# DLRM tower on one core: the extra gather kept for the first pair only, ids in lines of 32, and the second tile's gram two samples a matmul

## The chip, the cores and the metric

The kernel runs on one core of one Trainium2 chip. The metric is the device time in microseconds (us) of one execution; the median of three runs of the kernel before is 456.46 us.

## The reference

For each of 2048 samples, 32 features are looked up, one row of 128 floats from each of 32 tables. The dot products of every two different features of a sample (496 of them), with 16 dense values, make the 512 inputs of a small network:

```python
e = jnp.stack([tbl_0[ids[:, 0]], ..., tbl_31[ids[:, 31]]], axis=1)   # 2048 x 32 x 128
dot_products = jnp.einsum('bfd,bgd->bfg', e, e)
z = dot_products[:, iu, ju]                                          # upper triangle, 496
h = jnp.concatenate([z, dense_ctx], axis=1)
h = jnp.maximum(h @ W_top1 + b_top1, 0.0)                            # 512 x 512
h = jnp.maximum(h @ W_top2 + b_top2, 0.0)                            # 512 x 256
y = h @ W_top3                                                       # 256 x 1
```

## The kernel before

The samples are cut into 16 tiles of 128, and two tiles make a pair, so there are eight pairs of 256 samples. Pair 0 and the last pair are written out; pairs 1 to 6 run in hardware loops, one on each engine.

**Two ways to a row.** For 19 features the rows are gathered from memory: GpSimd (POOL) issues one indirect DMA for each feature and tile (L333), four features make a chunk, and a pair has ten chunks, five for each tile. TensorE turns each chunk with the identity (`turn`, L365), ScalarE (ACT) moves it into `rows_T` (L616). For 13 features whose tables have 1000 rows, the whole table is held in SBUF, split into a high and a low part (`split_table`, ACT at L710 and VectorE, DVE, at L841). DVE compares the ids with the row numbers (`compare`, L802), which makes one-hot columns, and TensorE multiplies table parts with them (`select`, L393). Features go two a unit: units 0 to 5 have two features and unit 6 has one. A unit takes 4 compares for each feature and half table, that is 16 in all (8 in unit 6), and 32 matmuls (16 in unit 6). One group of four compares fills one of six one-hot slots; a slot is written again only when TensorE has used it (`onehot_used`).

In pair 0 and in the last pair only ten features are selected (units 0 to 4). The three that are left are gathered like the others, by `gather_extra` (L305), which needs row numbers `extra_rows`: ACT issues four DMAs that bring ids element by element into `extra_ids` (L705), and DVE adds an offset (L873). These three instructions are the first of DVE's program; the first compares and table splits stand behind them. The slot of the second tile's extras is that of chunk 1, so POOL waits there until two chunks are turned (L302).

**The gram.** For each tile the products of all features of a sample with each other are made from `rows_T` into `gram_ps`. The first tile's gram (`gram_doubles`, L414) takes two samples a matmul: 64 columns by 64, 128 matmuls, of whose result only the two diagonal blocks are wanted. The second tile's (`gram_singles`, L423) takes one sample a matmul, 32 by 32, 256 matmuls. DVE then transposes the result into `pairs`: after doubles in four instructions, one for each quarter of the partitions (`turn_doubles`, L817), after singles in one over all partitions (`turn_singles`, L825). `merge_pairs` (L832, L836) puts the triangle and the dense values together, TensorE turns the result (`turn_pairs`, L432), and layers 1 to 3 follow (L453, L461, L442).

**Order in a pair.** TensorE runs in each loop step: `turn` 0, `select` 2, `turn` 1 and 2, `select` 3, `turn` 3, `turn_pairs` of the second tile of the pair before, `select` 4, `turn` 4, `select` 5, `turn` 5, `select` 6, layer 1 of the pair before, the first tile's gram, `turn` 6 and 7, `select` 0 of the next pair, `turn` 8 and 9, `select` 1 of the next pair, layer 2, `turn_pairs` of the first tile, the second tile's gram, layer 3. DVE runs in its step `to_first_gram` and `gram0_and_next`:

```python
def to_first_gram(i, o, edge=False):
    turn_singles(i, o - 1)
    compare(i, o, 3, (1,))
    merge_pairs(i, o - 1, 1)
    compare(i, o, 4)
    if not edge:
        compare(i, o, 5)
        compare(i, o, 6)
```

and then compares of the next pair's unit 0 and half of unit 1, the four transposes of the first tile, the rest of unit 1, the merge, unit 2 and half of unit 3. The last of these compares (the second feature of unit 3's first half) needs the slot of the first group of unit 2, so it waits until TensorE has used that.

SyncE (SP) loads tables in order, with ids of a unit between them (`load_id_rows`, L243); unit 2's ids reuse the buffer of unit 0's and wait for its compares. Tables from the seventh on wait until an earlier table's raw buffer has been split (L249).

Of the kernel before, what the change touches and what calls it, by code (L numbers as in the profile page):

```python
# [7 lines left out]
I32 = mybir.dt.int32  # L8
ALU = mybir.AluOpType
ACT = mybir.ActivationFunctionType  # L10

P = 128
# [3 lines left out]
N_SEL = 13  # L16
SEL_ROWS = 1000
# [17 lines left out]
FLEX = 10  # L35
# [43 lines left out]
def dlrm_tower(nc, dense, ids, ids_selected, tables_selected, tables_gathered,  # L79
# [10 lines left out]
    with ExitStack() as ctx:  # L90
        def sb(name, shape, dt=F32):
            return ctx.enter_context(nc.sbuf_tensor(name, shape, dt))
# [4 lines left out]
        def sem(name):  # L97
            return ctx.enter_context(nc.semaphore(name))
# [9 lines left out]
        id_rows = sb("id_rows", [P, 5, PAIR], I32)  # L108
        tile_ids = sb("tile_ids", [P, n_tiles, N_GATH], I32)

        extra_ids = sb("extra_ids", [P, 4, N_EXTRA], I32)
        extra_rows = sb("extra_rows", [P, 4, N_EXTRA], I32)
        dense_sb = sb("dense_sb", [P, n_tiles, N_DENSE])
        ident = sb("ident", [P, P])
# [59 lines left out]
        tile_ids_in = sem("tile_ids_in")  # L174
        chunk_in = [[sem(f"chunk_in{b}_{c}") for c in range(NC)] for b in range(2)]
        extra_ids_in = sem("extra_ids_in")
        extra_rows_ready = sem("extra_rows_ready")
        extra_in = [sem(f"extra_in{t}") for t in range(2)]
        extra_turned = sem("extra_turned")
# [111 lines left out]
        @block.gpsimd  # L291
        def _(pool):
            def gather_extra(p, t):
                edge = 2 * (p > 0) + t
                if t == 0:
                    pool.wait_ge(extra_rows_ready, 1)
                    if p > 0:

                        pool.wait_ge(chunk_turned, 2 * NC * (p - 1) + 9)
                else:  # L300

                    pool.wait_ge(chunk_turned, 2 * NC * p + 2)  # L302
                pool.nop(nofuse=True)
                for f in range(N_EXTRA):
                    nc.gpsimd.indirect_dma_start(  # L305
                        gathered[:, EXTRA_SLOT[t], f, :], None, tables_selected.rearrange("f p (k d) -> (f p k) d", d=P),
                        bass.IndirectOffsetOnAxis(ap=extra_rows[:, edge, f:f + 1], axis=0)).then_inc(extra_in[t], 16)

            for p in range(n_pairs):
                for t in range(2):  # L310
                    if p == 0 and t == 0:
                        pool.wait_ge(first_ids_in, 16)
                    elif p == 0:
                        pool.wait_ge(tile_ids_in, 16)
                    if p in (0, last) and t == 1:
                        gather_extra(p, 0)
                        gather_extra(p, 1)
                    for c, (first, n) in enumerate(CHUNKS):
                        cc = NC * t + c
                        earlier = 2 * NC * p + earlier_use(GATHER_SLOT, cc)  # L320
                        if earlier >= 0:

                            pool.wait_ge(chunk_turned, earlier + 1)
                        if p in (0, last) and cc == 8:

                            pool.wait_ge(extra_turned, 2 * (p > 0) + 1)
                        if p == 1 and cc == 1:

                            pool.wait_ge(extra_turned, 2)
                        pool.nop(nofuse=True)  # L330
                        for g in range(first, first + n):
                            slot_id = tile_ids[:, 2 * p + t, g:g + 1]
                            nc.gpsimd.indirect_dma_start(  # L333
                                gathered[:, GATHER_SLOT[cc], g - first, :], None, tables_gathered[g],
                                bass.IndirectOffsetOnAxis(ap=slot_id, axis=0)).then_inc(chunk_in[t][c], 16)

        @block.tensor
        def _(pe):
# [60 lines left out]

            def gram_waits(i, o, t):  # L400
                pe.wait_ge(chunk_moved, at(i, o, 2 * NC, NC * (t + 1)))
                edge = isinstance(i, int) and i + o in (0, last)
                pe.wait_ge(sel_moved, at(i, o, UNITS, FLEX_UNITS + t + 1 if edge else UNITS))
                if not (known_first(i, o) and t == 0):

                    pe.wait_ge(gram_read, at(i, o, 2, t))
# [11 lines left out]
            def gram_singles(t, half):  # L418

                for s in range(half * P // 8, (half + 1) * P // 8):  # L420
                    for j in range(4):
                        rows = rows_T[:, t, 4 * s + j, :]
                        last_op = nc.tensor.matmul(singles()[32 * j:32 * j + 32, s, :], rows, rows,  # L423
                                                   start=True, stop=True)
                if half == 1:
                    last_op.then_inc(gram_done, 1)
# [92 lines left out]
            pe.wait_ge(chunk_moved, 2 * NC)  # L519
            turn_pairs(0, 0, 0, 1)  # L520
            gram_waits(0, 0, 1)
            gram_singles(1, 0)
            gram_singles(1, 1)
            pe.wait_ge(weights_in, 80)
            with pe.Fori(0, n_pairs - 2) as i:
                to_first_gram(i, 1)
                select(i, 2, 0)
                turn(i, 1, 8)
                turn(i, 1, 9)
                select(i, 2, 1)  # L530

                pe.wait_ge(chunk_moved, at(i, 1, 2 * NC, 9))
                layer2(i, 0)
                pe.wait_ge(chunk_moved, at(i, 1, 2 * NC, 10))
                turn_pairs(i, 1, 0, 1)
                gram_waits(i, 1, 1)
                gram_singles(1, 0)
                gram_singles(1, 1)

                layer3(i, 0, 0)  # L540

# [41 lines left out]
                                                   start=(k == 0), stop=(k == K3 - 1))  # L583
                last_op.then_inc(y_done, 1)

            to_first_gram(0, last, True)

            pe.wait_ge(chunk_moved, 2 * NC * last + 7)
            layer2(0, last - 1)
# [20 lines left out]
        def _(act):  # L610
# [58 lines left out]
            def to_first_gram(i, o, edge=False):  # L669

                move_chunk(i, o, 0)
                move_unit(i, o, 2)
                move_chunk(i, o, 1)
                move_chunk(i, o, 2)
                move_unit(i, o, 3)
                move_chunk(i, o, 3)
                move_x0(i, o - 1, 1, 1)
                move_unit(i, o, 4)
                move_chunk(i, o, 4)
                if edge:  # L680
                    move_extra(last, 0, 1)
                    move_extra(last, 1, 0)
                    move_chunk(i, o, 5)
                else:
                    move_unit(i, o, 5)
                    move_chunk(i, o, 5)
                    move_unit(i, o, 6)
                move_x1(i, o - 1, 0)
                move_x1(i, o - 1, 1)

            def step_and_next(i, o):
                to_first_gram(i, o)
                for cc in range(6, 2 * NC):
# [7 lines left out]
            act.dma_start(tile_ids[:, 0, :], ids[0:P, :]).then_inc(first_ids_in, 16)  # L701
            act.dma_start(tile_ids[:, 1:, :], ids[P:, :].rearrange("(t p) g -> p t g", p=P)
                          ).then_inc(tile_ids_in, 16)
            for j, tile in enumerate(EDGE_TILES):
                act.dma_start(extra_ids[:, j, :], ids_selected[FLEX:N_SEL, tile * P:(tile + 1) * P].rearrange(  # L705
                    "f p -> p f"), allow_slow_non_contiguous=True).then_inc(extra_ids_in, 16)

            def split_table(f):
                act.wait_ge(table_in[f], 32)
# [20 lines left out]
            step_and_next(0, 1)  # L730
            with act.Fori(0, n_pairs - 3) as i:
                step_and_next(i, 2)
            to_first_gram(0, last, True)
            move_chunk(0, last, 6)
            move_chunk(0, last, 7)
            move_x2(0, last - 1)
# [51 lines left out]
        def _(dve):  # L788
# [15 lines left out]
                    closing = FLEX_ENTRIES if known_first(i, o) else None  # L804
                    last_op.then_inc(onehot_ready, len(ENTRIES) - j if j + 1 == closing else 1)

            def turn_doubles(i, o, q):

                if q == 0:

                    dve.wait_ge(gram_done, at(i, o, 2, 1))
                    if known_first(i, o):
                        dve.wait_ge(table_ready, N_SEL)
                    else:
                        dve.wait_ge(x0_done, at(i, o, 2))
                quadrant = slice(32 * q, 32 * q + 32)
                last_op = nc.vector.transpose(pairs[quadrant, :, :],  # L817
                                              doubles()[quadrant, :, q % 2, :].rearrange("p s g -> p g s"))
                if q == 3:
                    last_op.then_inc(gram_read, 1)  # L820
# [24 lines left out]

            def to_first_gram(i, o, edge=False):

                turn_singles(i, o - 1)
                compare(i, o, 3, (1,))
                merge_pairs(i, o - 1, 1)  # L850
                compare(i, o, 4)
                if not edge:
                    compare(i, o, 5)
                    compare(i, o, 6)
# [12 lines left out]
                compare(i, o + 1, 2)  # L867
                compare(i, o + 1, 3, (0,))

            dve.wait_ge(extra_ids_in, 64)  # L870
            for f in range(N_EXTRA):

                last_op = nc.vector.tensor_scalar(extra_rows[:, :, f], extra_ids[:, :, f], (FLEX + f) * SEL_ROWS, None,  # L873
                                                  ALU.add)
            last_op.then_inc(extra_rows_ready, 1)
            dve.wait_ge(row_no_in, 16)
            compare(0, 0, 0)
            split_table(0)
            split_table(1)
            compare(0, 0, 1, (0,))  # L880
# [12 lines left out]
            with dve.Fori(0, n_pairs - 2) as i:  # L893
                to_first_gram(i, 1)
                gram0_and_next(i, 1)
            to_first_gram(0, last, True)
            for q in range(4):
                turn_doubles(0, last, q)
            merge_pairs(0, last, 0)
# [52 lines left out]
```

## Time and profile before

| | us |
|---|---|
| runs | 453.69, 456.46, 457.38 |
| profiled execution, device time | 455.0 |
| its span, first to last instruction | 453.2 |
| TensorE matmul busy | 391.8 (86%) |
| DVE busy | 317.8 (70%) |
| POOL busy | 302.3 (67%) |
| ACT busy | 134.2 (30%) |

Times in the profile count from the first instruction of the span. A row of a timeline merges neighbouring instructions of one kind; in brackets stands how long the engine sat idle before it and what ended that. A chain goes back from the last instruction, at each step to what released it. "issue" is time in which an engine waited for nothing that the profile shows. PEclk is the granted TensorE clock as a share of 2.4 GHz.

### The profile page before, as it was taken

Reading aid. Unit: us, or ns where it says so; the run is one execution under the profiler, and the core shown is the slowest. Engines: PE = TensorE matmul, PEld = TensorE weight load, DVE = VectorE, ACT = ScalarE, POOL = GpSimd, SP = SyncE. Lnnn points to the kernel's source line nnn. Section 1 sums busy time; section 2 is a strip of 40 time slices with the busy share of each in tenths; the row PEclk is TensorE's granted clock in tenths of the full one; section 3 lists DMA queues with packets and bytes.
Section 4 is the critical chain, followed back from the end, with each engine's and each line's share of the span. In section 5 each row is a group of like instructions: output and inputs, shape, how many; then the busy total and the mean of one; then the engine's idle time right before and its main releaser. Section 6 shows DMA issues by size and latency. Waiting matters only on the chain.

```text
span 453.2 us, 13777 instructions
## 1 busy us (share of the span) xinstructions
PE 391.8 (86%) x5596; PEld 366.6 (81%) x5596; DVE 317.8 (70%) x876; ACT 134.2 (30%) x226; POOL 302.3 (67%) x320
## 2 busy tenths in 40 slices
PE   0019686799997999999999999999999999999877
PEld 0018575699896999989898989899998989897777
DVE  0079969869692895959785995879595987580411
ACT  1304541233222422242323321243114332243312
POOL 5750587777777777777776777767776777757500
PEclk9999998989998999999999999999999999999989
DMA  6937868334423243335523333324322444431100
GB/s 135 227 76 194 199 133 256 87 76 99 107 61 94 75 98 89 77 77 100 89 73 88 80 97 89 78 68 107 95 75 70 94 87 80 98 65 52 48 4 0
DMA packets 33738, 43.04 MB, mean 95 GB/s; under 512 B 12825, under 2 KB 26521, under 8 KB 33714
## 3 DMA queue, kind: packets, MB, share of 16 engines
q1 hardware_dynamic: 19826, 21.81, 23.2%
q0 software_dynamic: 10112, 20.73, 17.4%
q10 hardware_dynamic: 3776, 0.17, 0.7%
q8 instruction: 16, 0.26, 0.2%
q14 instruction: 8, 0.07, 0.0%
HBM read 42.67 MB, written 0.01 MB: 94 GB/s over the span
## 4 chain that ended last, share of the span: by engine, by line
PE 76%; DMA 6%; issue 5%; POOL 5%; DVE 5%; ACTq 1%; ACT 1%; POOLq 0%
PE sel_ps L393 39%; PE work_ps L453 9%; PE work_ps L365 7%; PE gram_ps L423 6%; POOL gathered L333 5%; PE gram_ps L414 5%; PE work_ps L461 5%; DMA extra_ids<-ids_selected 4%; DVE onehot L802 3%; DMA gathered<-table,tile_ids 2%; DVE table_lo L841 2%; PE work_ps L432 1%; ACTq L705 1%; PE gram_ps L557 1%; PE work_ps L557 1%
## 5 line engine op out<-in xcount | busy, mean ns | idle before, releaser
L333 POOL DMA_INDIRECT gathered<-table,tile_ids x304 | 289.7, 953 | 101.5 <-issue 88.5
L802 DVE TENSOR_SCALAR onehot<-id_rows,row_no 128x256 fp32r<-128x256 int32 x784 | 243.6, 386 | 38.7 <-PE sel_ps L393 38.3
L393 PE MATMUL sel_ps<-onehot,table_hi 125*128 125x256 f32 x784 | 201.3, 295 | 38.9 <-DVE table_lo L841 38.3
L393 PE MATMUL sel_ps<-onehot,table_lo 125*128 125x256 f32 x784 | 194.3, 286 | 0.0
L393 PEld LDWEIGHTS sel_ps<-onehot,table_hi 125*128 125x128 f32 x784 | 152.6, 195 | 43.2 <-DVE table_lo L841 39.0
L393 PEld LDWEIGHTS sel_ps<-onehot,table_lo 125*128 125x128 f32 x784 | 152.7, 195 | 0.0
L632 ACT ACTIVATE rows_T<-sel_ps 128x512 f32<-128x512 f32 (+1 forms) x52 | 32.7, 632 | 132.1 <-PE sel_ps L393 104.1
L616 ACT ACTIVATE rows_T<-work_ps 128x512 f32<-128x512 f32 (+1 forms) x80 | 51.9, 685 | 63.9 <-PE work_ps L365 63.9
L817 DVE STREAM_TRANSPOSE pairs<-gram_ps 32x1024 f32<-32x1024 f32 x32 | 39.9, 1245 | 43.9 <-PE gram_ps L414 43.6
L365 PE MATMUL work_ps<-ident,gathered 128*128 128x128 f32 x304 | 45.0, 279 | 7.8 <-DMA gathered<-table,tile_ids 5.0
L453 PE MATMUL work_ps<-x,w_sb 128*128 128x256 f32 x224 | 49.5, 379 | 0.0
L453 PEld LDWEIGHTS work_ps<-x,w_sb 128*128 128x128 f32 x224 | 42.0, 190 | 5.4
L365 PEld LDWEIGHTS work_ps<-ident,gathered 128*128 128x128 f32 x304 | 34.6, 143 | 10.5 <-DMA gathered<-table,tile_ids 5.7
L423 PE MATMUL gram_ps<-rows_T 128*32 128x32 f32 x2048 | 27.9, 200 | 8.8 <-issue 6.6
L423 PEld LDWEIGHTS gram_ps<-rows_T 128*32 128x32 f32 x2048 | 23.2, 109 | 14.0 <-issue 13.4
L414 PEld LDWEIGHTS gram_ps<-rows_T 128*64 128x64 f32 x1024 | 30.5, 138 | 2.6 <-issue 2.6
L414 PE MATMUL gram_ps<-rows_T 128*64 128x64 f32 x1024 | 31.6, 223 | 0.0
L305 POOL DMA_INDIRECT gathered<-tables_selected,extra_rows x12 | 12.4, 1030 | 23.8 <-PE work_ps L365 20.7
L461 PE MATMUL work_ps<-x,w_sb 128*128 128x256 f32 x112 | 25.4, 380 | 0.4 <-ACT rows_T L616 0.4
L461 PEld LDWEIGHTS work_ps<-x,w_sb 128*128 128x128 f32 x112 | 20.8, 190 | 3.2 <-ACT rows_T L616 0.6
L650 ACT ACTIVATE x<-work_ps,vectors 128x256 f32<-128x256 f32 x28 | 11.8, 471 | 38.0 <-PE work_ps L453 38.0
L658 ACT ACTIVATE x<-work_ps,vectors 128x256 f32<-128x256 f32 x14 | 5.9, 470 | 42.4 <-PE work_ps L461 42.4
(47 smaller groups left out, 133.0 us busy)
## 6 DMA issues: line engine op xcount, KB each, us to landing
id_rows<-ids_selected SPq DMA_DIRECT2D x47, 256.0 KB
gathered<-table,tile_ids POOLq DMA_INDIRECT x304
w_sb<-tables_selected SPq DMA_DIRECT2D x6, 448.0 KB
x<-tables_selected SPq DMA_DIRECT2D x4, 448.0 KB
pairs<-tables_selected SPq DMA_DIRECT2D x3, 448.0 KB
w_sb<-w SPq DMA_DIRECT2D x1, 1024.0 KB, 7.6
id_rows<-ids_selected SPq DMA_DIRECT2D x7, 128.0 KB
w_sb<-w SPq DMA_DIRECT2D x1, 512.0 KB, 8.1
```

Source lines behind the costliest of these rows:

```text
L305: nc.gpsimd.indirect_dma_start(gathered[:, EXTRA_SLOT[t], f, :], None, tables_selected.rearrange("f p (k d) -> (f p k) d", d=P), bass.Indi ...
L333: nc.gpsimd.indirect_dma_start(gathered[:, GATHER_SLOT[cc], g - first, :], None, tables_gathered[g], bass.IndirectOffsetOnAxis(ap=slot_id, ...
L365: last_op = nc.tensor.transpose(work_ps[:, chunk_bank[cc] if bank is None else bank, g, :], gathered[:, GATHER_SLOT[cc], g, :], ident[:, :])
L393: last_op = nc.tensor.matmul(sel_ps[:, u % 2, e, :], part[0:SEL_P, 2 * u + e, k, :], onehot[0:SEL_P, ONEHOT_SLOT[j], kk, :], start=(e == 0 ...
L414: last_op = nc.tensor.matmul(gram_ps[64 * j:64 * j + 64, 64 * s:64 * s + 64], rows, rows, start=True, stop=True)
L423: last_op = nc.tensor.matmul(singles()[32 * j:32 * j + 32, s, :], rows, rows, start=True, stop=True)
L453: last_op = nc.tensor.matmul(layer_ps(m, n), w1_sb[:, k, first:first + P], x0[:, k, :], start=(k == 0), stop=(k == K1 - 1))
L461: last_op = nc.tensor.matmul(layer_ps(0, n), w2_sb[:, k, n * P:(n + 1) * P], x1[:, k, :], start=(k == 0), stop=(k == K2 - 1))
L616: nc.scalar.activation(rows_T[:, t, :, N_SEL + first:N_SEL + first + n], work_ps[:, chunk_bank[cc] if bank is None else bank, 0:n, :].rear ...
L632: nc.scalar.activation(rows_T[:, :, :, 2 * u:2 * u + n].rearrange("p t s e -> p (t s) e"), sel_ps[:, u % 2, 0:n, :].rearrange("p e s -> p ...
L802: last_op = nc.vector.tensor_scalar(onehot[:, ONEHOT_SLOT[j], kk, :], unit_ids(u, e), row_no[:, k:k + 1], None, ALU.is_equal)
L817: last_op = nc.vector.transpose(pairs[quadrant, :, :], doubles()[quadrant, :, q % 2, :].rearrange("p s g -> p g s"))
```

## The change

Three things are changed.

1. Only pair 0 gathers 22 features. The last pair selects all 13 from SBUF like the pairs of the loop, so its six extra gathers, their waits and turns go, and `select` 5 and 6 and `compare` 5 and 6 come.
2. The extras' ids come as lines of 32 ids: 16 DMAs of three lines of 128 bytes into `extra_lines`, which POOL clears first, then one DVE transpose in blocks of 32 by 32 into `extra_ids`. DVE does this and the three additions after the compares of unit 0 instead of before.
3. The second tile's gram is made by `gram_doubles(1)` in all pairs but the last. DVE transposes it in four instructions, two ahead of the second half of unit 3's compares and two behind it.

```diff
-        extra_ids = sb("extra_ids", [P, 4, N_EXTRA], I32)
+        extra_lines = sb("extra_lines", [P, P // 4], I32)
+        extra_ids = sb("extra_ids", [P, P // 4], I32)
...
+            nc.gpsimd.memset(extra_lines[:, :], 0).then_inc(lines_cleared, 1)
...
-                    if p in (0, last) and t == 1:
+                    if p == 0 and t == 1:
                         gather_extra(p, 0)
                         gather_extra(p, 1)
...
             gram_waits(0, 0, 1)
-            gram_singles(1, 0)
-            gram_singles(1, 1)
+            gram_doubles(1)
...
                 gram_waits(i, 1, 1)
-                gram_singles(1, 0)
-                gram_singles(1, 1)
+                gram_doubles(1)
...
-            to_first_gram(0, last, True)
+            to_first_gram(0, last)
...
+            act.wait_ge(lines_cleared, 1)
             for j, tile in enumerate(EDGE_TILES):
-                act.dma_start(extra_ids[:, j, :], ids_selected[FLEX:N_SEL, tile * P:(tile + 1) * P].rearrange(
-                    "f p -> p f"), allow_slow_non_contiguous=True).then_inc(extra_ids_in, 16)
+                for b in range(4):
+                    row, first = 32 * b + N_EXTRA * j, tile * P + 32 * b
+                    act.dma_start(extra_lines[row:row + N_EXTRA, :], ids_selected[FLEX:N_SEL, first:first + 32]
+                                  ).then_inc(extra_ids_in, 16)
...
             def to_first_gram(i, o, edge=False):
-                turn_singles(i, o - 1)
+                turn_doubles(i, o - 1, 0, 1)
+                turn_doubles(i, o - 1, 1, 1)
                 compare(i, o, 3, (1,))
+                turn_doubles(i, o - 1, 2, 1)
+                turn_doubles(i, o - 1, 3, 1)
                 merge_pairs(i, o - 1, 1)
...
-            dve.wait_ge(extra_ids_in, 64)
-            for f in range(N_EXTRA):
-                last_op = nc.vector.tensor_scalar(extra_rows[:, :, f], extra_ids[:, :, f], (FLEX + f) * SEL_ROWS, None,
-                                                  ALU.add)
-            last_op.then_inc(extra_rows_ready, 1)
             dve.wait_ge(row_no_in, 16)
             compare(0, 0, 0)
+            dve.wait_ge(extra_ids_in, 256)
+            nc.vector.transpose(extra_ids[:, :], extra_lines[:, :]).then_inc(extra_ids_turned, 1)
+            dve.wait_ge(extra_ids_turned, 1)
+            for f in range(N_EXTRA):
+                last_op = nc.vector.tensor_scalar(
+                    extra_rows[:, :, f], extra_ids[:, 0:4 * N_EXTRA].rearrange("p (j f) -> p j f", f=N_EXTRA)[:, :, f],
+                    (FLEX + f) * SEL_ROWS, None, ALU.add)
+            last_op.then_inc(extra_rows_ready, 1)
             split_table(0)
...
-            to_first_gram(0, last, True)
+            to_first_gram(0, last)
             for q in range(4):
                 turn_doubles(0, last, q)
```

## Rows read from the trace of the kernel before

**Rows 1.** The page, part 4: the chain that ended last, by engine
```profile
PE 76%; DMA 6%; issue 5%; POOL 5%; DVE 5%; ACTq 1%; ACT 1%; POOLq 0%
```

**Rows 2.** Timeline of DVE, one loop step: start, us, engine, line, tiles, count, [idle before]
```profile
278.34 5.02 DVE L817 STREAM_TRANSPOSE pairs<-gram_ps 32x1024 f32<-32x1024 f32 x4 [4.62 <-PE gram_ps L414]
...
297.32 1.36 DVE L802 TENSOR_SCALAR onehot<-id_rows,row_no 128x256 fp32r<-128x256 int32 x4 [4.61 <-PE sel_ps L393]
298.72 1.25 DVE L825 STREAM_TRANSPOSE pairs<-gram_ps 128x1024 f32<-128x1024 f32 x1
...
303.14 20.05 DVE L802 TENSOR_SCALAR onehot<-id_rows,row_no 128x256 fp32r<-128x256 int32 x64
```

**Rows 3.** Chain in order of time, the same step: start, us, engine, tile, line, count
```profile
291.64 1.08 PE gram_ps L423 x71
...
295.21 0.26 PE work_ps L442 x16
...
295.68 0.65 PE work_ps L365 x4
296.33 3.83 PE sel_ps L393 x32
...
314.90 2.06 PE sel_ps L393 x16
...
323.87 3.88 PE gram_ps L414 x128
```

**Rows 4.** The same view, pair 0 and the loop's first step
```profile
88.77 1.97 issue
...
92.84 4.31 PE sel_ps L393 x32
...
120.81 3.88 PE gram_ps L414 x128
...
141.87 2.75 issue
```

**Rows 5.** Stretches: each engine's busy us (count), then PEclk, DMA share, GB/s
```profile
92.00:93.00 1.00, 1.00 (x6) 0.87 (x6) 0.00 (x0) 1.00 (x3) 0.93 (x1) 0.50 0.51 154
```

**Rows 6.** Timeline of PE in the last pair
```profile
394.47 0.63 PE L365 MATMUL work_ps<-ident,gathered 128*128 128x128 f32 x4
...
418.65 3.95 PE L414 MATMUL gram_ps<-rows_T 128*64 128x64 f32 x128
```

**Rows 7.** Timeline of DVE in the first 60 us
```profile
25.07 0.31 DVE L873 TENSOR_SCALAR extra_rows<-extra_ids 128x4 int32<-128x4 int32 x3 [25.07 <-DMA extra_ids<-ids_selected]
...
30.18 1.21 DVE L841 TENSOR_TENSOR table_lo<-pairs,table_hi 125x1024 fp32r<-125x1024 f32 x1
...
35.69 2.18 DVE L802 TENSOR_SCALAR onehot<-id_rows,row_no 128x256 fp32r<-128x256 int32 x8
...
41.03 2.35 DVE L841 TENSOR_TENSOR table_lo<-w_sb,table_hi 125x1024 fp32r<-125x1024 f32 x2
```

**Rows 8.** DMA issues in the first 60 us: KB each, us to landing
```profile
tile_ids<-ids ACTq DMA_DIRECT2D x1, 142.5 KB, 12.2
...
extra_ids<-ids_selected ACTq DMA_DIRECT2D x4, 1.5 KB, 16.6
```

**Rows 9.** Timeline of ACT in the first 60 us
```profile
1.21 0.47 ACTq L702 DMA_DIRECT2D tile_ids<-ids  x1
1.71 7.68 ACTq L705 DMA_DIRECT2D extra_ids<-ids_selected  x4
...
18.68 1.06 ACT L710 ACTIVATE table_hi<-x 125x1024 fp32r<-125x1024 f32 x1 [3.53 <-DMA x<-tables_selected]
22.28 1.06 ACT L710 ACTIVATE table_hi<-w_sb 125x1024 fp32r<-125x1024 f32 x1 [2.55 <-DMA w_sb<-tables_selected]
```

**Rows 10.** Timeline of POOL in the first 60 us and in pair 5
```profile
48.75 1.92 POOL L305 DMA_INDIRECT gathered<-tables_selected,extra_rows  x1 [17.87 <-PE work_ps L365]
...
297.11 0.94 POOL L333 DMA_INDIRECT gathered<-table,tile_ids  x1 [2.27 <-PE work_ps L365]
```

More of the change, by code:

```diff
@@ L176, in dlrm_tower @@
         extra_ids_in = sem("extra_ids_in")
+        lines_cleared = sem("lines_cleared")
+        extra_ids_turned = sem("extra_ids_turned")
         extra_rows_ready = sem("extra_rows_ready")
@@ L323, in _ @@
                             pool.wait_ge(chunk_turned, earlier + 1)
-                        if p in (0, last) and cc == 8:
+                        if p == 0 and cc == 8:
                             pool.wait_ge(extra_turned, 2 * (p > 0) + 1)
@@ L401, in gram_waits @@
                 pe.wait_ge(chunk_moved, at(i, o, 2 * NC, NC * (t + 1)))
-                edge = isinstance(i, int) and i + o in (0, last)
+                edge = isinstance(i, int) and i + o == 0
                 pe.wait_ge(sel_moved, at(i, o, UNITS, FLEX_UNITS + t + 1 if edge else UNITS))
@@ L805, in compare, with turn_doubles @@
                     last_op.then_inc(onehot_ready, len(ENTRIES) - j if j + 1 == closing else 1)
-            def turn_doubles(i, o, q):
-                if q == 0:
+            def turn_doubles(i, o, q, t=0):
+                if q == 0 and t == 1:
+                    dve.wait_ge(gram_done, at(i, o, 2, 2))
+                    dve.wait_ge(x0_done, at(i, o, 2, 1))
+                elif q == 0:
                     dve.wait_ge(gram_done, at(i, o, 2, 1))
@@ L895, in _ @@
                 gram0_and_next(i, 1)
-            to_first_gram(0, last, True)
+            to_first_gram(0, last)
             for q in range(4):
```

## The prediction

> **What bounds the kernel now.** I read the page first. The chain that ended last is 76% TensorE, with DMA, POOL and DVE at 5 or 6% each [rows 1], and the lines of TensorE in it are the selects, the layers and the grams. A matmul kernel paced by its own matmuls would gain from fewer of them. So the question is whether TensorE waits anywhere for the engine that gets the new work, DVE.
>
> For that I took one loop step and laid DVE's timeline beside the chain in order of time. TensorE starts the step with turn 0 at 295.68 and select 2 at 296.33 [rows 3]. DVE sits idle for 4.61 us until 297.32, when the first group of select 2 has been used and its one-hot slot is free [rows 2]. From there DVE does not stop: four compares, the transpose of the singles at 298.72, half of unit 3, the merge, and from 303.14 a run of 64 compares in 20.05 us, 0.313 us each [rows 2]. The first 40 of these are units 4, 5 and 6. They end at 303.14 + 40 x 0.313 = 315.7. TensorE's select 6 ends at 314.90 + 2.06 = 316.96 [rows 3], which is 1.3 us later, about the time of its last eight matmuls (3.83 us for 32 makes 0.96) with a little latency. So select 6 ends when DVE lets it end. Between 297.3 and 317.0 DVE sets the pace, and in the rest of the step TensorE does. The slack of TensorE in this stretch of 19.7 us is small: seven eighths of select 2, selects 3 to 5 and the half-size select 6 make 2.9 + 3 x 3.83 + 1.9 = 16.3 us, and 23 turns between them at up to 0.16 (0.65 for four, [rows 3]) up to 3.7. At most a microsecond or so is left.
>
> The start is another matter. DVE does nothing until 25.07, because the first instructions of its program wait for the extras' ids [rows 7]; those DMAs take 16.6 us to land [rows 8]. TensorE can't select before the tables are split, so everything up to the second tile's gathers is late by this. POOL shows it: it sits 17.87 us until 48.75, waiting for the turn of chunk 1 [rows 10].
>
> **Part 1: four transposes for one.** After doubles DVE takes 5.02 us for four instructions, after singles 1.25 us for one [rows 2]: +3.77 us, and with the merge now right behind the last transpose I take 3.8. They stand between 297.32 and 303.14, that is, inside the stretch that DVE paces. No cover is there: the idle 4.61 us lie ahead of a compare that waits for a slot, and DVE's queue runs in order. What is late next: the merge and with it turn_pairs, then each group of units 4 to 6, then layer 1 and the first gram. It happens in the steps of pairs 1 to 7, seven times: +26.6 us.
>
> **Part 2: the gram itself.** The singles with their short gaps take 295.21 - 291.64 = 3.57 us, the doubles 3.88 [rows 3]. So 128 matmuls of two samples are no shorter than 256 of one; +0.3 us, seven times, +2.2. But at their first execution, in pair 0 and in the loop's first step, the singles stop for 1.97 and 2.75 us with nothing that the profile shows to wait for, while the doubles of the first tile, run for the first time in that loop step, took 3.88 without a stop [rows 4]. I take it that the stops belong to the dense run of small instructions and go. After the first stop the granted clock is 0.50, the 1.2 GHz level [rows 5], and a select takes 4.31 us instead of 3.83 [rows 3, 4]. Gone in all: 1.97 + 2.75 + 2 x 0.48 = 5.7 us. Bounds: 0, if the stops only move, and 5.7.
>
> **Part 3: the last pair.** Without units 5 and 6 it takes 418.65 - 394.47 = 24.2 us from turn 0 to the first gram [rows 6]; a loop step takes 323.87 - 295.68 = 28.2 [rows 3]. It becomes a loop step: +4.0, take 3.9, as turn 0's first rows start a little earlier in one view than in the other. The six gathers saved on POOL lie beside TensorE and are worth nothing here.
>
> **Part 4: the start.** The ids for the tiles, issued at 1.21, take 12.2 us and land near 13.9 [rows 8, 9]. The lines follow them on ACT's queue; 16 issues of 0.47 us [rows 9] make 7.5 us, about what the four old ones took (7.68), so ACT is as busy as before. The 48 short lines should land at 14 to 16 us. The compares of unit 0, which lay between 25.4 and 30.2 [rows 7], run before that. So the first table_lo could start near 16 instead of 30.18: a gain of 14.2 us, the upper bound. If the lines land no earlier than the old ids, only the reordering is left: 30.18 - 25.38 = 4.8, say 4.7 with the transpose, the lower bound. In between stand the tables. Table 3 was there at 22.28, 3.6 us after table 2 [rows 9]. At that pace table 4 comes at 25.9, the ids of unit 2, half its size, at 27.7, and table 5 at 31.3; with 1.06 for ACT's part [rows 9] and 1.2 for DVE's, select 2 could start near 33.6, where it had to wait for the row that ends at 41.03 + 2.35 = 43.4 before [rows 7]. That is 9.8 us. The pace holds small transfers that are gone later, so I take 11. This carries through: chunk 1 is turned after select 2, POOL resumes then, and its 22 gathers lead to the second tile of pair 0.
>
> **The sum.** -11 (start) - 5.7 (stops) + 2.2 (doubles) + 26.6 (transposes) + 3.9 (last pair) = +16.0 us. The profiled execution took 455.0 us, 1.8 more than its span of 453.2 and 1.5 less than the median of 456.46. So 455.0 + 16.0 = 471 us, 3% over the median. With the best bounds (-14.2, -5.7, no cost of doubles on TensorE, 26.6, 3.9) it is 465.6; with the worst (-4.7, no stop gone) 483.
>
> **Rivals.** *The transposes are covered* (the other side: faster). Were TensorE, and not DVE, what ends selects 5 and 6, the 26.6 us would not count, and the time would be 444.4. For it: TensorE holds most of the chain [rows 1], and DVE idles twice 4.6 us a step [rows 2]. Against it: both idle times end before or after the paced stretch, and the 64 compares run without a gap. It decides from the point where 2.8 of the 3.8 us a step are hidden. 10%.
>
> *POOL's rest speeds the compares.* While POOL waited, between 30.9 and 48.75 [rows 10], eight compares took 2.18 us, 0.27 each [rows 7]; beside gathers they take 0.313 [rows 2]. A longer step gives POOL more rest. If it fell on the 40 compares, it would give back 40 x 0.043 = 1.7 us a step, 12 in all, and the time would be 459. For it: the difference in the rows. Against it: POOL's rest in pair 5 ends at 297.11 with turn 0 [rows 10], just where the paced stretch begins, and a longer rest would be there too. 7%. The page SBUF — State Buffer of the Trainium skill (section SBUF: two separate sides) has VectorE and GpSimd share one port pair that one of them holds for a whole instruction; a slowdown by a seventh in these rows is milder than one blocking the other.
>
> *The lines land late.* The start then gains 4.7 instead of 11: 477.3. For it: the old ids took 16.6 us behind the same transfers [rows 8]. Against it: they were four DMAs of 384 single ids each. 13%.
>
> *A doubled gram takes half the time.* If the time went by the number of matmuls, seven doubles would take 1.8 us and not 3.88: -14.7, and 456.3. The row of the first tile's doubles speaks against it in so many words: 128 in 3.88 us [rows 3, 4]. 3%. The Trainium skill says in TensorEngine Tiling (Array Packing), section Instruction Overhead, that a matmul of one column takes as long as one of 60; by that rule the halving would hold. The trace shows about 14 ns for a matmul of 32 columns and 30 ns for one of 64, so here the row decides.
>
> **How the numbers follow.** My forecast has 67%. About 1% is what a measurement of this kernel can tell from no change, so "same" is 451.9 to 461.0. Faster: the covered transposes, 10%. Same: POOL's rest and the halved gram, 10%. Slower: the forecast and the late lines, 80%. The likeliest case by itself reaches from 465.6 to 477, and with late lines and the stops kept to 483. The range of 459 to 481 takes in POOL's rest and leaves out the covered transposes, the halved gram and the very end above, about 17%.
>
> **What would show it.** After the change DVE's row ahead of the 64 compares should show four transposes of 1.25 us, two on each side of eight compares, and a loop step should take near 32 us from turn 0 to the first tile's gram instead of 28.2. In the chain, pieces of select 4 should fall apart into groups of eight matmuls 1.25 us apart, and DVE's share rise. If it stays under 29 us, part 1 is wrong. DVE's first compares should start before 10 us and the first table_lo near 16; POOL's wait that ended at 48.75 should end near 38. If no stop of 2 us is left in the first two second-tile grams, part 2 is right. The last pair should take the same 32 us there.

## The result and the profile after

The changed kernel takes 470.94 us, the median of four runs (469.01 to 475.44); the kernel before took 456.92 in the same comparison. The ratio is 1.033, with a 95% interval of 1.023 to 1.042: slower by about 3%. The profiled execution took 469.01 us, with a span of 466.9; before it was 455.0, with 453.2.

The page after, parts 1, 3 and 4: busy time, one DMA queue, and the chain that ended last by engine.

```profile
PE 408.5 (87%) x4742; PEld 381.1 (82%) x4742; DVE 353.2 (76%) x922; ACT 134.8 (29%) x226; POOL 298.1 (64%) x315
...
q8 instruction: 15, 0.25, 0.2%
...
PE 67%; DVE 19%; issue 5%; DMA 3%; ACTq 2%; POOL 2%; ACT 1%; DVEq 0%; POOLq 0%
```

TensorE executes 854 matmuls fewer and is busy longer; its share of the chain fell from 76% [rows 1] to 67%, and DVE's rose from 5% to 19%. The timeline of DVE over one loop step after, with the columns of [rows 2]:

```profile
298.74 1.35 DVE L807 TENSOR_SCALAR onehot<-id_rows,row_no 128x256 fp32r<-128x256 int32 x4 [4.99 <-PE sel_ps L397]
300.12 2.49 DVE L825 STREAM_TRANSPOSE pairs<-gram_ps 32x1024 f32<-32x1024 f32 x2
302.63 2.47 DVE L807 TENSOR_SCALAR onehot<-id_rows,row_no 128x256 fp32r<-128x256 int32 x8
305.13 2.52 DVE L825 STREAM_TRANSPOSE pairs<-gram_ps 32x1024 f32<-32x1024 f32 x2
307.75 0.43 DVE L840 COPY_PREDICATED pairs<-mask,pairs 128x256 f32<-128x256 int32 x1
...
308.54 20.07 DVE L807 TENSOR_SCALAR onehot<-id_rows,row_no 128x256 fp32r<-128x256 int32 x64
```

From the slot's release to the run of 64 compares it is now 9.80 us, where it was 5.82 [rows 2]. The chain in order of time over the same step shows what TensorE does meanwhile:

```profile
292.69 3.88 PE gram_ps L418 x128
...
297.09 0.65 PE work_ps L369 x4
...
309.90 1.22 PE sel_ps L397 x8
...
311.15 1.22 PE sel_ps L397 x8
...
312.40 1.22 PE sel_ps L397 x8
...
313.65 1.22 PE sel_ps L397 x8
...
322.38 6.91 PE work_ps L457 x32
329.29 3.88 PE gram_ps L418 x128
```

The 32 matmuls of select 4, 3.83 us when nothing holds them [rows 3], now go eight at a time, 1.25 us apart: the pace of four compares. From turn 0 to the first gram it is 329.29 - 297.09 = 32.2 us instead of 28.2.

The start after, DVE's timeline and then POOL's:

```profile
7.55 5.03 DVE L807 TENSOR_SCALAR onehot<-id_rows,row_no 128x256 fp32r<-128x256 int32 x16 [7.55 <-DMA id_rows<-ids_selected]
18.72 0.21 DVE L884 STREAM_TRANSPOSE extra_ids<-extra_lines 128x32 int32<-128x32 int32 x1 [6.15 <-DMA extra_lines<-ids_selected]
...
19.19 1.22 DVE L849 TENSOR_TENSOR table_lo<-pairs,table_hi 125x1024 fp32r<-125x1024 f32 x1
...
21.46 2.64 DVE L807 TENSOR_SCALAR onehot<-id_rows,row_no 128x256 fp32r<-128x256 int32 x8
...
31.53 2.35 DVE L849 TENSOR_TENSOR table_lo<-w_sb,table_hi 125x1024 fp32r<-125x1024 f32 x2
```

```profile
39.23 3.34 POOL L308 DMA_INDIRECT gathered<-tables_selected,extra_rows  x1 [8.00 <-PE work_ps L369]
...
281.14 0.95 POOL L337 DMA_INDIRECT gathered<-table,tile_ids  x1 [2.98 <-PE work_ps L369]
298.52 0.95 POOL L337 DMA_INDIRECT gathered<-table,tile_ids  x1 [3.89 <-PE work_ps L369]
```

The first table_lo is 11 us earlier than in [rows 7], and POOL's wait ends at 39.23 instead of 48.75 [rows 10].

To see where the time went, one needs the same points in both chains: the turn of pair 0's chunk 8, then first grams. The chain in order of time of the kernel before (rows not shown above) and after:

```profile
79.92 0.66 PE work_ps L365 x4
...
174.60 3.88 PE gram_ps L414 x128
...
224.63 3.88 PE gram_ps L414 x128
...
373.13 3.88 PE gram_ps L414 x128
```

```profile
71.79 0.66 PE work_ps L369 x4
...
168.03 3.88 PE gram_ps L418 x128
...
221.64 3.88 PE gram_ps L418 x128
...
383.09 3.88 PE gram_ps L418 x128
```

TensorE's timeline after has the last pair's turn 0 and first gram, which [rows 6] shows for before:

```profile
404.49 0.66 PE L369 MATMUL work_ps<-ident,gathered 128*128 128x128 f32 x4
...
436.36 3.95 PE L418 MATMUL gram_ps<-rows_T 128*64 128x64 f32 x128
```

A loop step went from (373.13 - 224.63) / 3 = 49.5 us to (383.09 - 221.64) / 3 = 53.8, so a step costs +4.3. The way from the first gram of pair 2 to that of pair 6, four steps, became 215.1 instead of 198.5, which makes +4.1 a step. In the last pair it is 436.36 - 404.49 = 31.9 us from turn 0 to the first gram, instead of 24.2 [rows 6].

| stretch, us | before | after | change | predicted term |
|---|---|---|---|---|
| to the turn of pair 0's chunk 8 | 79.9 | 71.8 | -8.1 | start, -11 |
| to the first gram of pair 2 | 94.7 | 96.2 | +1.6 | two steps, and the stops -5.7 |
| to the first gram of pair 6 | 198.5 | 215.1 | +16.5 | four steps |
| to the first gram of the last pair | 45.5 | 53.3 | +7.8 | one step, and +3.9 |
| to the end of the span | 34.6 | 30.5 | -4.0 | none |

With +4.3 a step, the stops and the slow matmuls behind them gave back 8.6 - 1.6 = 7.0 us, and the last pair's selects cost 7.8 - 4.3 = 3.5 (with +4.1 a step, 6.6 and 3.7).

### The profile page after: what moved, and what is told of

It is laid out like the page before. It is cut to its first block, busy times and chain, and to the rows that moved or that the text cites. A ratio compares the mean times of both kernels' runs of the same rounds, so it can differ in the third digit from the quotient of the medians.

```text
span 466.9 us, 12122 instructions
## 1 busy us (share of the span) xinstructions
PE 408.5 (87%) x4742; PEld 381.1 (82%) x4742; DVE 353.2 (76%) x922; ACT 134.8 (29%) x226; POOL 298.1 (64%) x315
## 4 chain that ended last, share of the span: by engine, by line
PE 67%; DVE 19%; issue 5%; DMA 3%; ACTq 2%; POOL 2%; ACT 1%; DVEq 0%; POOLq 0%
PE sel_ps L397 31%; PE gram_ps L418 12%; PE work_ps L457 10%; DVE onehot L807 9%; DVE pairs L825 6%; PE work_ps L465 5%; PE work_ps L369 5%; DVE table_lo L849 2%; DMA extra_lines<-ids_selected 2%; ACTq L710 2%; POOL gathered L337 2%; DMA gathered<-table,tile_ids 1%; PE work_ps L559 1%; DVE pairs L840 1%; ACT rows_T L618 1%
## 5 line engine op out<-in xcount | busy, mean ns | idle before, releaser
L807 DVE TENSOR_SCALAR onehot<-id_rows,row_no 128x256 fp32r<-128x256 int32 x808 | 251.3, 386 | 42.8 <-PE sel_ps L397 34.7
L397 PE MATMUL sel_ps<-onehot,table_hi 125*128 125x256 f32 x808 | 213.4, 301 | 32.8 <-DVE table_lo L849 27.6
L397 PE MATMUL sel_ps<-onehot,table_lo 125*128 125x256 f32 x808 | 204.7, 290 | 0.0
L397 PEld LDWEIGHTS sel_ps<-onehot,table_hi 125*128 125x128 f32 x808 | 160.5, 199 | 40.9 <-DVE table_lo L849 28.5
L397 PEld LDWEIGHTS sel_ps<-onehot,table_lo 125*128 125x128 f32 x808 | 160.7, 199 | 0.0
L825 DVE STREAM_TRANSPOSE pairs<-gram_ps 32x1024 f32<-32x1024 f32 x60 | 74.7, 1246 | 40.7 <-PE gram_ps L418 30.5
L634 ACT ACTIVATE rows_T<-sel_ps 128x512 f32<-128x512 f32 (+1 forms) x54 | 33.6, 625 | 136.7 <-PE sel_ps L397 113.7
L418 PEld LDWEIGHTS gram_ps<-rows_T 128*64 128x64 f32 x1920 | 57.2, 138 | 3.8 <-issue 3.8
L418 PE MATMUL gram_ps<-rows_T 128*64 128x64 f32 x1920 | 59.3, 223 | 0.1
L457 PE MATMUL work_ps<-x,w_sb 128*128 128x256 f32 x224 | 49.5, 379 | 0.0
L641 ACT ACTIVATE x<-work_ps 128x512 f32<-128x512 f32 x15 | 16.8, 1123 | 10.3 <-PE work_ps L436 10.3
L436 PE MATMUL work_ps<-ident,pairs 128*128 128x128 f32 x60 | 9.4, 280 | 11.0 <-DVE pairs L844 10.3
L436 PEld LDWEIGHTS work_ps<-ident,pairs 128*128 128x128 f32 x60 | 6.8, 141 | 13.5 <-DVE pairs L844 10.1
```

The lines of the kernel that those rows point to most:

```text
L397: last_op = nc.tensor.matmul(sel_ps[:, u % 2, e, :], part[0:SEL_P, 2 * u + e, k, :], onehot[0:SEL_P, ONEHOT_SLOT[j], kk, :], start=(e == 0 ...
L418: last_op = nc.tensor.matmul(gram_ps[64 * j:64 * j + 64, 64 * s:64 * s + 64], rows, rows, start=True, stop=True)
L436: last_op = nc.tensor.transpose(work_ps[:, bank, k, :], pairs[:, g:g + P // N_FEAT, :].rearrange("p g f -> p (g f)"), ident[:, :])
L457: last_op = nc.tensor.matmul(layer_ps(m, n), w1_sb[:, k, first:first + P], x0[:, k, :], start=(k == 0), stop=(k == K1 - 1))
L634: nc.scalar.activation(rows_T[:, :, :, 2 * u:2 * u + n].rearrange("p t s e -> p (t s) e"), sel_ps[:, u % 2, 0:n, :].rearrange("p e s -> p ...
L641: nc.scalar.activation(x0[:, :, t * P:(t + 1) * P].rearrange("p k (s q) -> p k q s", q=4), work_ps[:, bank, :, :].rearrange("p k (q s) -> ...
```

## The experiments

**One transpose behind doubled grams.** TensorE's part of the change stays, DVE's goes.

```diff
-                turn_doubles(i, o - 1, 0, 1)
-                turn_doubles(i, o - 1, 1, 1)
+                turn_singles(i, o - 1)
                 compare(i, o, 3, (1,))
-                turn_doubles(i, o - 1, 2, 1)
-                turn_doubles(i, o - 1, 3, 1)
                 merge_pairs(i, o - 1, 1)
```

> The changed kernel with its doubled grams on TensorE, but with one DVE transpose over all partitions after the second tile's gram instead of four (this part of the gram's result is left out, so y differs; the time is that of one 1.25 us transpose). Theory A (the three further transposes lie in the stretch that DVE paces): from the slot's release at 298.74 to the run of 64 compares at 308.54 the changed kernel takes 9.80 us, the kernel before took 5.82; the 4.0 us go in seven steps, 28 us in all, so about 443 us, and 28.2 us from turn 0 to the first gram instead of 32.2. Theory B (the doubles cost on TensorE): no transposes matter, about 468 to 471 us.

442.02 us, ratio to before 0.965 (0.957 to 0.972). Its chain in order of time:

```profile
210.53 3.88 PE gram_ps L418 x128
...
359.68 3.88 PE gram_ps L418 x128
```

A step takes (359.68 - 210.53) / 3 = 49.7 us. All of the loss, and 29 us in all, goes with three DVE instructions a step; theory B falls.

**Singles.** The diff above, and singles on TensorE too; lines and last pair stay as changed.

```diff
-                gram_doubles(1)
+                gram_singles(1, 0)
+                gram_singles(1, 1)
```

> The changed kernel with the second tile's gram undone: singles and one transpose in all pairs; the lines of ids and the last pair's selects stay. Theory A: as with one transpose, 443 us, less 2 us for the shorter singles (3.57 against 3.88 us), plus the stops of 2.0 and 2.8 us and the slow selects behind them if these belong to the singles (5.7 us): about 447 us; if the stops do not come back, 441. Theory B: the same about 441 to 447, but then the kernel with one transpose must be 20 us slower than this one.

448.19 us, ratio 0.980 (0.972 to 0.987): as theory A has it with the stops back. It is 6 us slower than the kernel with one transpose, although 3.57 us of singles are shorter than 3.88 of doubles. TensorE stops again in pair 0's singles, for 1.21 us, and for longer near the end of the loop's first second-tile gram, with a slow select behind it, as its chain in order of time shows:

```profile
133.03 3.92 issue
...
138.83 4.59 PE sel_ps L397 x32
```

**Doubles alone.** The kernel before with parts 1 and 2 of the prediction and nothing else of the change.

```diff
-                gram_singles(1, 0)
-                gram_singles(1, 1)
+                gram_doubles(1)
...
-                turn_singles(i, o - 1)
+                turn_doubles(i, o - 1, 0, 1)
+                turn_doubles(i, o - 1, 1, 1)
                 compare(i, o, 3, (1,))
+                turn_doubles(i, o - 1, 2, 1)
+                turn_doubles(i, o - 1, 3, 1)
```

> The kernel before with the doubled second gram and its four transposes alone. Theory A: 456.9 + 28 (transposes) + 2 (doubles) - 6 (stops) = 481 us. If the parts of the change depended on each other (the loss only appears with the earlier start), it would stay near 457 to 465.

475.61 us, ratio 1.037 (1.029 to 1.045), some 5 us less than expected of A, for which no run shows a reason, but far from the alternative: this part alone makes the kernel slower.

**Two transposes in the idle time.** The same instructions as in the change, two of them at another place in DVE's queue (`compare` gets an argument for one feature alone).

```diff
                 compare(i, o + 1, 2)
-                compare(i, o + 1, 3, (0,))
+                compare(i, o + 1, 3, (0,), 0)
+                turn_doubles(i, o, 0, 1)
+                turn_doubles(i, o, 1, 1)
+                compare(i, o + 1, 3, (0,), 1)
```

> The changed kernel with two of the four transposes of the second tile moved ahead of the compare that waits for a one-hot slot (the second feature of unit 3's first half). In the changed kernel the gram ends at 296.57 and the slot comes at 298.74, so 2.2 us of DVE's idle time can hold most of the 2.5 us. Theory A (queue position sets the price): 2.2 us less in seven steps, 15 us: about 456 us. Rival C (DVE's load as such sets the time): no gain, 471 us.

455.19 us, ratio 0.995 (0.991 to 0.999); 16 us less than the changed kernel's 470.94, where 15 were expected. By its first grams a step takes (372.52 - 217.81) / 3 = 51.6 us, 2.2 less than the changed kernel's. DVE's timeline has the two in the idle time:

```profile
290.54 2.50 DVE L825 STREAM_TRANSPOSE pairs<-gram_ps 32x1024 f32<-32x1024 f32 x2 [2.87 <-PE gram_ps L418]
293.05 3.73 DVE L807 TENSOR_SCALAR onehot<-id_rows,row_no 128x256 fp32r<-128x256 int32 x12
296.81 2.52 DVE L825 STREAM_TRANSPOSE pairs<-gram_ps 32x1024 f32<-32x1024 f32 x2
```

So it is the place in the queue that has the price, not DVE's load: rival C falls.

**Lines alone.** Only the ids' way to SBUF, as in the change.

> The kernel before with the ids in lines and the compares of unit 0 ahead of them, and nothing else of the change. In the changed kernel the first table_lo starts at 19.19 us instead of 30.18, and the first tile's gram of pair 1 is 8 us earlier in the kernel with singles (112.1 against 120.8). Theory A (the start carries through to the end): 457.5 - 8.5 = 449 us. Rival (POOL's gathers of the second tile take the gain back): 455 or more.

448.37 us, ratio 0.983 (0.975 to 0.991). The start's gain carries through, 7.3 us of the 8.5.

**The last pair alone.**

```diff
-            to_first_gram(0, last, True)
+            to_first_gram(0, last)
```

(on TensorE, ACT and DVE, and POOL's and TensorE's conditions for the last pair with it.)

> The kernel before with the last pair selecting all 13 features, and nothing else. By the prediction: 28.2 us from turn 0 to the first gram instead of 24.2, +4.0, about 461 us. But in the changed kernel the way from the last pair's first gram to the end is 30.5 us, in the kernel before 34.5, because two stops of TensorE (0.88 and 1.84 us) and the half clock behind them are gone. If that goes with the last pair's new instructions, the two cancel: 457 us.

456.72 us, ratio 1.002 (0.997 to 1.006). The two cancel within the noise. The timelines of TensorE behind the last pair's first gram in the kernel before have these stops:

```profile
434.25 0.72 PE L557 MATMUL work_ps<-x,w_sb 128*128 128x128 f32 x5 [0.88 <-issue]
434.89 1.25 PE L423 MATMUL gram_ps<-rows_T 128*32 128x32 f32 x123
437.98 0.26 PE L423 MATMUL gram_ps<-rows_T 128*32 128x32 f32 x5 [1.84 <-issue]
```

After the second stop the granted clock there is 0.50 from 439 to 441 us, and the next 16 matmuls (L557) take 3.60 us, against 2.05 in this kernel. Here the same stretch runs through, from a first gram that starts 3.5 us later:

```profile
422.18 3.95 PE L414 MATMUL gram_ps<-rows_T 128*64 128x64 f32 x128
...
437.30 1.58 PE L423 MATMUL gram_ps<-rows_T 128*32 128x32 f32 x128
```

**Lines first.** Lines alone, with their 16 DMAs issued ahead of the large load of tile ids.

```diff
-            act.dma_start(tile_ids[:, 1:, :], ...).then_inc(tile_ids_in, 16)
             act.wait_ge(lines_cleared, 1)
...
+            act.dma_start(tile_ids[:, 1:, :], ...).then_inc(tile_ids_in, 16)
```

> Lines alone, and their 16 DMAs issued on ACT's queue ahead of the 142.5 KB of tile ids instead of behind them. Theory A (the lines are late because they queue behind the tile ids): the first table_lo starts near 13 to 14 us instead of 18.6 to 19.2, DVE's chain of compares and splits follows it, 4 us less than lines alone: about 445 us. Rival (the pace of the tables is the bound by then): at most 1 us less, 448.

446.52 us, ratio 0.979 (0.971 to 0.987), 1.9 us under lines alone, which their intervals don't tell apart. The reason that theory A gave is shown, in DVE's timeline:

```profile
14.10 0.21 DVE L883 STREAM_TRANSPOSE extra_ids<-extra_lines 128x32 int32<-128x32 int32 x1 [1.38 <-DMA extra_lines<-ids_selected]
```

The lines come about 4 us sooner, and DVE's chain follows with no gap over 0.3 us. But in the profiled execution little of it arrives, and not for the rival's reason, the tables. The tile ids are now the ones behind: they land 23.3 us after their issue instead of 12.7, and POOL's extra gathers wait for them, as its timeline shows:

```profile
31.17 4.28 POOL L308 DMA_INDIRECT gathered<-tables_selected,extra_rows  x1 [3.32 <-DMA tile_ids<-ids]
```

POOL comes to the other gathers of the second tile at 42.24, against 43.27 with lines alone. Chunk 8 is turned 2.3 us earlier than with lines alone (67.54 against 69.83), and then TensorE stops for 3.86 us in pair 0's singles, where it stopped for 1.65. The timeline of TensorE has the stop ahead of the last 59 singles, with lines first and then with lines alone:

```profile
82.43 1.00 PE L427 MATMUL gram_ps<-rows_T 128*32 128x32 f32 x59 [3.86 <-issue]
```

```profile
80.21 0.78 PE L427 MATMUL gram_ps<-rows_T 128*32 128x32 f32 x59 [1.65 <-issue]
```

So the singles went on at 82.43 and 80.21: the kernel that was ahead before the stop is behind after it. That the earlier start makes the stop longer isn't shown: the next kernel has its lines as late as lines alone and the same TensorE program, and it stops there for 4.03 us.

**One transpose in the idle time.** Lines alone, with the singles' one transpose ahead of the waiting compare.

```diff
-                compare(i, o + 1, 3, (0,))
+                compare(i, o + 1, 3, (0,), 0)
+                turn_singles(i, o)
+                compare(i, o + 1, 3, (0,), 1)
...
-                turn_singles(i, o - 1)
                 compare(i, o, 3, (1,))
```

> Lines alone, and the one transpose after the singles moved ahead of the compare that waits for a one-hot slot, into DVE's idle time. DVE's part of the stretch gets 1.17 us shorter. Theory A (TensorE has less than a microsecond of slack there, 19.7 us with at least 18.8 of its own work): 0.85 us less in seven steps, 6 us: about 443 us. Rival (DVE alone sets the stretch): 1.17 x 7 = 8 us: 441. If DVE did not set it: 449.

445.73 us, ratio 0.973 (0.964 to 0.982): 2.6 us under lines alone, less than half of what theory A gave, and the intervals overlap here too. A step is (366.19 - 218.90) / 3 = 49.1 us by its first grams, with lines alone 49.5:

```profile
218.90 3.88 PE gram_ps L418 x128
...
366.19 3.88 PE gram_ps L418 x128
```

In this kernel no wait for DVE is left in the chain of a step. So TensorE's own work is 49.1 us a step in this profile, and the slack was 0.4 us and not 0.85, which over seven steps agrees with the 2.6.

**The last two together**, with the last pair and the second gram as in the kernel before.

> Singles, lines of ids issued ahead of the tile ids, and the one transpose of the singles moved into DVE's idle time; the last pair as in the kernel before. Lines first took 446.5, the early transpose 445.7, lines alone 448.4 us in one set of runs. If the two small gains add up: 448.4 - 1.9 - 2.6 = 444 us, about 12 us (2.6%) under the kernel before. If the early start is lost in pair 0 and the first loop step, where TensorE waits for POOL's gathers and stops by itself, it stays at 446.

442.92 us, ratio 0.969 (0.964 to 0.974): 3.1% under the kernel before, and faster than both kernels of this study. It is near the 444 expected if the two small gains add up; neither gain by itself is clear of the noise.

## Why the prediction was right, and where it was not

**The total.** The forecast change was +16.0 us, the measured one +14.0, by the medians (470.94 - 456.92) and by the profiled executions (469.01 - 455.0) alike. That the total of 471 was met to a tenth is luck: it was counted from the profiled 455.0, which lies 1.9 below the median of this comparison.

**The transposes (part 1).** Shown. Three more DVE instructions stood in the stretch that DVE paces; taking them out takes the loss out, and moving two of them into the idle time takes out half. The price was 9.80 - 5.82 = 4.0 us a step instead of 3.8, with a short wait at the merge and between the instructions. The rival that they are covered is refuted by the run of doubles alone. In the prediction's sum of TensorE's work, select 2 has three quarters left at 297.32 and not seven eighths, as one group of eight matmuls of 32 is done; its 2.9 us is the three quarters. The slack was under a microsecond, as it said: 0.4.

**The gram on TensorE (part 2).** 3.88 us in every step after, as in the row of the first tile. The Trainium skill, in TensorEngine Tiling (Array Packing), section Instruction Overhead, has a matmul of one column take as long as one of 60, from which, as an estimate, half as many would take half the time. Here a matmul of 32 columns takes 14 ns and one of 64 takes 30, and the measurement decides. Both terms make 4.1 us a step, and the step rose by 4.1 to 4.3. That the stops go with the singles was sized at 5.7 us and gave about 7, as the half clock behind a stop costs more than the 0.48 us of one select. The chain before has, behind the loop's stop:

```profile
145.40 1.11 PE work_ps L365 x4
146.50 4.66 PE sel_ps L393 x32
```

Turn 0 takes 1.11 us instead of 0.65 and the select 4.66 instead of 3.83. Four kernels with doubled second grams (the changed one, one transpose, doubles alone, two in the idle time) have no stop of TensorE in the second-tile grams of pair 0 and of the loop's first step; the seven with singles all stop in both, in the loop for 2.75 us in the kernel before and for 3.4 to 4.2 in the other six.

**The start (part 4): a mis-sized term.** The lines were to land at 14 to 16 us and landed at 18.7, and 8.1 us came through to pair 0's second tile where 11 were counted. Lines first shows the cause of the late landing: ahead of the tile ids on ACT's queue the lines are there at 14.10, and at 15.65 in the last kernel, which has the same order. The bounds, 4.7 and 14.2, held it. The prediction's sum went by the pace of the tables, which put select 2 near 33.6, and the row that it waits for ends at 31.53 + 2.35 = 33.9. That is luck: the tables held nothing up, since with lines first the same row starts at 26.89 without a wait. The late lines set it, and the compares behind them, eight in 2.64 us beside POOL's gathers where they took 2.18 before [rows 7]. At that row 43.4 - 33.9 = 9.5 us are gained, close to the 9.8 that the prediction's rows gave; raising it to 11 was not borne out. The size is known only roughly: the six kernels with lines behind the tile ids turn chunk 8 between 69.83 and 72.86 us, 7.1 to 10.1 ahead of the kernel before.

**The last pair (part 3): the step that failed.** The prediction had it cost 3.9 us with nothing in return. The selects cost 3.5, but the way from the last first gram to the end became 4.0 us shorter, since two stops and the half clock behind the second of them went; the run of the last pair alone shows no cost clear of the noise. Why the stops go with the new instructions isn't shown. I had the stops of pair 0 and the loop in the sum and had not looked for those of the last pair. The sum is near for this reason too: 3 us too much gain at the start and 4 too little at the end stand against each other.

**POOL's rest.** It is there, 3.0 and 3.9 us a step, but at turns that lie outside the paced stretch, which begins with the compare at 298.74. The 64 compares still take 20.07 us. The difference that the rival read in the rows is there at the start instead, where eight compares take 2.64 us while POOL gathers.

**What stays open.** Why TensorE stops. The stops have fixed places in its program: in pair 0 ahead of the last 59 singles and in the loop's first step ahead of the last five, in all seven kernels with singles, whatever the time. Three of these (lines first, one transpose in the idle time, the last two together) have a short gap as well, of 0.23 to 0.38 us, 128 matmuls ahead of the long one in the loop's first step. In the last pair of the kernel before, 5 + 123 = 128 matmuls lie between the two stops, which with as many weight loads are 256 instructions. The Trainium skill, in Runtime: NRT & Kernel Launch, section Instruction fetch mechanics, has instructions fetched in blocks of 256 while the block before is executed, and the places agree with that. By that figure, as an estimate, the 512 instructions of the singles would use up two blocks in 3.57 us and the 256 of the doubles one in 3.88. The profile counts 16 packets on the instruction queue before and 15 after, but no run here shows when a block landed, so that a late block is the cause is argued and not shown.

## What to carry to other kernels

Read for each stretch of a step which engine ends it, and price an added instruction by its place in that engine's queue: the same two transposes cost 2.2 us more a step behind a waiting compare than ahead of it. An engine that is 70% busy can still set the pace of a stretch, and what is added there is paid in full. Look for stops in every stretch that a change rewrites, not only where a gain is expected.

## What the runs showed of the hardware that was not expected

A matmul of 64 columns with its weights took 30 ns against 14 for one of 32, so two samples in one matmul saved nothing. TensorE's stops sit at fixed places in its program, and their length is not set by it: four kernels with the same TensorE program (lines alone, lines first, one transpose in the idle time, the last two together) stop in pair 0 for 1.65, 3.86, 4.03 and 3.26 us. Behind the last pair's first gram all six kernels that gather 22 features in the last pair stop ahead of the last five singles, for 1.56 to 1.84 us, and in the five that select 13 the longest gap there is 0.45 us. And an earlier start is not always an earlier end: lines that came 4 us sooner turned chunk 8 2.3 us sooner, and a stop that was 2.2 us longer took that back.
